# One block for node features, edge attention and last stage, with an unlooped matrix program for the edges

**Profile.** One profiled execution on the slowest core, in us unless ns is written; L12 is line 12 of the kernel. 1 busy time (PEld: TensorE's weight loads), 2 busy tenths in 40 slices (PEclk: granted clock), 3 DMA queues, 4 the chain that ended last, 5 costly groups with the idle time before them and its releaser, 6 DMA issues. The chain is left out here.

```text
span 3375.0 us, 90500 instructions
## 1 busy us (share of the span) xinstructions
PE 3091.9 (92%) x29156; PEld 2413.8 (72%) x29156; DVE 2501.9 (74%) x4470; ACT 2068.1 (61%) x3262; POOL 294.3 (9%) x361
## 2 busy tenths in 40 slices
PE   7988599999999999999947799999999999999777
PEld 4446466666666666666425699999999999999633
DVE  3666788888888888888356787777778787777676
ACT  1544444444444444444234699888889998999344
POOL 0221000000000000000044300000000000000112
PEclk8999799999999999999978899999999999999889
DMA  4444323333333333333131311111124111111233
GB/s 145 153 158 101 65 71 81 81 81 81 81 81 82 82 81 81 85 77 81 22 105 52 127 49 46 46 46 49 46 77 143 52 57 56 46 49 52 88 114 127
DMA packets 205750, 269.59 MB, mean 80 GB/s; under 512 B 12192, under 2 KB 152736, under 8 KB 203232
## 3 DMA queue, kind: packets, MB, share of 16 engines
q1 hardware_dynamic: 195808, 224.37, 21.0%
q0 software_dynamic: 9728, 41.95, 7.3%
HBM read 271.20 MB, written 62.19 MB: 99 GB/s over the span
## 5 line engine op out<-in xcount | busy, mean ns | idle before, releaser
L1437 PE MATMUL psum<-x_parts,upper 128*128 128x195 bf16 x8192 | 1189.2, 251 | 75.9 <-DVE num L1351 39.6
L1437 PE MATMUL psum<-x_parts,lower 128*128 128x130 f16 x8192 | 1188.5, 223 | 0.0
L1301 ACT ACTIVATE gate<-s_row,gate_d 128x512 int8<-128x512 f32 x1792 | 1109.7, 709 | 127.7 <-DMA s_row<-srow_dram 73.1
L1437 PEld LDWEIGHTS psum<-x_parts,upper 128*128 128x128 fp8e4 x8192 | 805.8, 98 | 68.1 <-issue 65.6
L1437 PEld LDWEIGHTS psum<-x_parts,lower 128*128 128x128 fp8e4 x8192 | 809.2, 99 | 14.0 <-issue 14.0
L487 PE MATMUL psum<-h_t,g 128*128 128x256 f16 x6144 | 679.7, 274 | 49.4 <-DVE strip L549 35.0
L487 PEld LDWEIGHTS psum<-h_t,g 128*128 x6144 | 603.3, 98 | 126.5 <-issue 50.2
L1333 DVE TENSOR_TENSOR lower<-gate,edges 128x512 int32<-128x512 int32 x512 | 352.9, 689 | 56.2 <-DMA edges<-edge_dram 18.8
L504 PE MATMUL psum<-v,prob 128*128 (+1 forms) x1024 | 389.6, 380 | 0.0
L503 PE MATMUL psum<-v,prob 128*128 (+1 forms) x1024 | 389.6, 380 | 0.0
L502 PE MATMUL psum<-v,prob 128*128 (+1 forms) x1024 | 389.6, 380 | 0.0
(11 more groups left out here) (180 smaller groups left out, 3012.5 us busy)
## 6 DMA issues: line engine op xcount, KB each, us to landing
adj<-adjT SPq DMA_DIRECT2D x256, 256.0 KB, 2.7
edges<-edge_dram SPq DMA_DIRECT2D x64, 512.0 KB, 4.2
edge_dram<-adjT POOLq DMA_DIRECT2D x32, 512.0 KB, 11.9
s_row<-srow_dram SPq DMA_DIRECT2D x64, 256.0 KB, 3.3
key_t<-keyT SPq DMA_DIRECT2D x8, 1024.0 KB, 5.8
x_tile<-x SPq DMA_DIRECT2D x32, 256.0 KB, 3.1
value_t<-valueT SPq DMA_DIRECT2D x8, 1024.0 KB, 5.5
ht_dram<-h_stage SPq DMA_DIRECT2D x16, 512.0 KB, 2.9
```

What stands on the lines that cost most here:

```text
L1301: ins = nc.scalar.activation(gate[:, c % RING, a], s_row[:, h % 2], ACT.Sign, scale=1.0, bias=node["gate_d"][:, t:t + 1, gr * GROUP + h])
L1437: return nc.tensor.matmul(psum[:, h % 2 * SUBS + s, cols], stationary, x[:, h, tile].rearrange("p q c -> p (q c)"), start=start, stop=stop ...
```

**Old kernel.**

| what | value |
| --- | --- |
| time before, median of 3 executions | 3367.2 us (3363.51 to 3369.64) |
| the profiled execution: time, span of its trace | 3376.82 us, 3375.0 us |
| TensorE matmul busy | 3091.9 us (92%) |
| VectorE busy | 2501.9 us (74%) |
| ScalarE busy | 2068.1 us (61%) |
| GpSimd busy | 294.3 us (9%) |
| edge attention: first matmul | 1932.27 us |
| edge attention: matmuls of the line 1437 | 16384 |

**Computes.**

```python
h = jnp.maximum(_layernorm(x, axis=-1), 0.0)
x = x + _L0_gnn_ref(h, key, value, adj, ...)        # first layer, not touched
h = jnp.maximum(_layernorm(x, axis=-1), 0.0)
x = x + _L1_gnn_ref(h, adj, ...)

def _L1_gnn_ref(x, adj, W, a1, a2, W1, b1, W2, b2, W3, b3, W4, b4):   # 8 heads of 64
    Wh = jnp.einsum('nf,hfd->hnd', x, W)
    e_src = jnp.einsum('hnd,hd->hn', Wh, a1)
    e_dst = jnp.einsum('hnd,hd->hn', Wh, a2)
    e = jax.nn.leaky_relu(e_src[:, :, None] + e_dst[:, None, :], 0.2)
    e = jnp.where(adj[None] > 0, e, -9e15)
    att = jax.nn.softmax(e, axis=-1)
    h = jax.nn.elu(jnp.einsum('hnm,hmd->hnd', att, Wh))
    enc = jnp.transpose(h, (1, 0, 2)).reshape(x.shape[0], -1)
    out = jax.nn.relu(enc @ W1.T + b1)
    out = jax.nn.relu(out @ W2.T + b2)
    out = jax.nn.relu(out @ W3.T + b3)
    return out @ W4.T + b4
```

**Modification.**

- Node features, edge attention and last stage share one block. Instead of the two meetings between them, each engine waits for the semaphores of those results whose buffers it uses; a dictionary `made` hands these semaphores and values on. Buffers of the stages lie over each other, so their order is changed.
- Edges and score rows of the first edge block are loaded while the features are still being made. VectorE waits in front of the edge attention until all stage buffers are stored.
- TensorE's program of the edge attention is written out for all 8 blocks of a group instead of a loop, and its waits no longer carry an increment.
- In the last stage, weights, encodings and constants are loaded and prepared once the third head of the last edge block is used; VectorE places the last head's sums among the last stage's first operations.
- ELU: the clamp at zero moves from VectorE to ScalarE (a Relu), and VectorE joins the two with one operation. VectorE splits the second layer's output before it joins the ELU of a later block.
- The last bias is added by a matmul of its own for each output tile (a row block of ones against the bias in bf16 terms) instead of by GpSimd.
- In the node features some small operations of VectorE and GpSimd stand at other places in their programs.

```diff
-def head_features(nc, sems, d, psum, x1_dram, w_half_dram, parts_dram, srow_dram, node, x_parts, words):
+def head_features(nc, sems, block, d, psum, x1_dram, w_half_dram, parts_dram, srow_dram, node, x_parts, words):
...
+        h_t = sb("h_t2", [P, BLOCKS, 2, T, 512], F16)
+        rows = sb("rows", [HEADS, 2, 512])
         w_half = sb("w_half", [P, 2, T, WIDE], F16)
         ident = sb("ident2", [P, P])
-        h_t = sb("h_t2", [P, 2, T, NODES], F16)
...
-        block = ctx.enter_context(nc.Block())
+        gate_ready, mean_copied = sem("gate_ready"), sem("mean_copied")
+        made = {}
...
-            for s in range(STAGES):
+
+            def store_stages(s0, s1):
+                for s in range(s0, s1):
+                    store_stage(s)
+
+            def store_stage(s):
                 u = 4 * s + 3
                 tiles = slice(s * T, (s + 1) * T)
                 sp.wait_ge(x1_mid, u + 1)
                 sp.wait_ge(x1_low, u + 1)
-                sp.wait_ge(columns_done, 2 + 2 * s + 2)
+                sp.wait_ge(columns_done, 2 * s + 2 + (2 if s > 5 else 0))
                 sp.dma_start(parts1[:, :, tiles], stage1[:, s % 2].rearrange("p h t k c -> p h t (k c)")).then_inc(stage_stored[s % 2], 16)
                 sp.wait_ge(x2_low, u + 1)
                 sp.dma_start(parts2[:, :, tiles], stage2[:, s % 2].rearrange("p h t k c -> p h t (k c)")).then_inc(stage_stored[s % 2], 16)
-            for par in range(2):
-                sp.wait_ge(rows_stored[par], 16 * BLOCKS // 2)
-                sp.wait_ge(stage_stored[par], 32 * STAGES // 2)
+
+            store_stages(0, 4)
+            made["store_stages"] = store_stages
...
-                pool.wait_ge(fac_cast, 3)
-                pool.wait_ge(fac_left, 3)
...
-                if u == 5:
+                if u == 24:
                     group_columns()
-                if u >= 7 and u % 4 == 3:
-                    if u == 7:
-                        stage_columns(0)
+                if u == 3:
+                    pool.wait_ge(fac_cast, 3)
+                    pool.wait_ge(fac_left, 3)
+                if u % 4 == 3:
                     stage_columns(u // 4)
...
+                    if q % 2 == 0 and 1 <= p < PAIRS - 1:
+                        shift_of(p + 1)
                     if p + 2 < PAIRS:
                         stats_of(q + 4)
-                    if q and q % T == 0:
+                    if q > T and q % T == 1:
...
-                    shift_of(p + 2)
...
+        made.update({"features": (feature_done, 2 * PAIRS), "products": ((f1_done, 2 * PAIRS), (f2_done, 2 * PAIRS)),
+                "parts": tuple((s, 2 * PAIRS) for s in (x1_high, x1_mid, x1_low, x2_high, x2_low)),
+                "columns": (columns_done, 2 + 2 * STAGES), "rows": tuple((s, 16 * BLOCKS // 2) for s in rows_stored),
+                "stages": tuple((s, 32 * STAGES // 2) for s in stage_stored),
+                "gates": (gate_ready, 1), "mean": (mean_copied, 1), "factors": (fac_done, 4), "feature_done": feature_done})
+        return made
...
                 if gr == 0:
+                    for p in range(PIECES):
+                        sp.wait_ge(made["feature_done"], 4 * (p // 2 + 1))
+                        load_edges(0, p)
+                    for stored, value in made["rows"]:
+                        sp.wait_ge(stored, value)
                     for h in range(2):
                         load_s(0, 0, h)
-                    for p in range(PIECES):
-                        load_edges(0, p)
+                    made["store_stages"](PIECES, TILES // CHUNK)
...
+            act.sem_inc(below_done, RING)
+            act.wait_ge(*made["gates"])
+            act.wait_ge(*made["features"])
...
             dve.sem_inc(cells_used, RING)
+            dve.wait_ge(*made["features"])
+            dve.wait_ge(*made["mean"])
+            dve.wait_ge(*made["columns"])
+            dve.wait_ge(*made["factors"])
+            for stored, value in made["stages"]:
+                dve.wait_ge(stored, value)
+            for done, value in made["parts"]:
+                dve.wait_ge(done, value)
             for gr in range(GROUPS):
                 heads(gr, START, (gr - 1, BLOCKS - 1, GROUP - 1) if gr else None)
                 with dve.Fori(1, BLOCKS) as b:
                     heads(gr, b, (gr, b - 1, GROUP - 1))
-            for step in range(STEPS):
-                combine(GROUPS - 1, BLOCKS - 1, GROUP - 1, step)
-            for step in range(2):
-                correct(GROUPS - 1, BLOCKS - 1, step)
+            def last_steps(k0, k1):
+
+                for k in range(k0, k1):
+                    if k < STEPS:
+                        combine(GROUPS - 1, BLOCKS - 1, GROUP - 1, k)
+                    else:
+                        correct(GROUPS - 1, BLOCKS - 1, k - STEPS)
+
+            made["last_steps"] = last_steps
...
-                wait_alone(pe, cells_done, n + 1, sems.pe)
+                pe.wait_ge(cells_done, n + 1)
...
+            pe.sem_inc(head_step, 14)
+            for done, value in (*made["products"], *made["parts"], made["columns"]):
+                pe.wait_ge(done, value)
             for gr in range(GROUPS):
 
-                with pe.Fori(0, BLOCKS) as b:
+                for b in range(BLOCKS):
                     for h in range(GROUP):
                         if gr:
                             pe.wait_ge(parts_in[h], 32)
-                        wait_alone(pe, head_step, 14 + (head_number(gr, b, h) - 2) * 7 + 2, sems.pe)
+                        pe.wait_ge(head_step, 14 + (head_number(gr, b, h) - 2) * 7 + 2)
                         for c in range(CHUNKS):
                             chunk(gr, b, h, c)
 
-
-def mlp(nc, sems, d, psum, x1_dram, enc_dram, words, mlp_in):
+        final = head_number(GROUPS - 1, BLOCKS - 1, GROUP - 1)
+        made["third_head_used"] = (cells_used, RING + final * CHUNKS)
+        made["last_head_used"] = (cells_used, RING + (final + 1) * CHUNKS)
+        made["third_head_summed"] = (head_step, 14 + (final - 1) * 7 + 2)
+        made["last_head_summed"] = (head_step, 14 + final * 7 + 2)
+        made["enc_stored"] = (enc_stored, (GROUPS - 1) * BLOCKS * SUBS * 16, SUBS * 16)
...
-            def products(out, tiles, stationary, moving):
+            def products(out, tiles, stationary, moving, fresh=True):
                 for t in range(tiles):
                     for a, b in ((0, 0), (0, 1), (1, 0)):
-                        last = nc.tensor.matmul(out, stationary(a, t), moving(b, t), start=(t == 0 and a + b == 0),
+                        last = nc.tensor.matmul(out, stationary(a, t), moving(b, t), start=(fresh and t == 0 and a + b == 0),
                                                 stop=(t == tiles - 1 and a == 1))
...
             def last_layer(b, subs):
                 pe.wait_ge(relu_low, b * 5 + 5)
+                pe.wait_ge(bias_step, 12)
                 for s in subs:
                     pe.wait_ge(out_done, b * SUBS + s + 1)
+                    nc.tensor.matmul(psum[:, 6 + s % 2, :], ones[:], b4_terms[:], start=True, stop=False)
                     products(psum[:, 6 + s % 2, :], 2, lambda a, t: a3[:, a, t, s * P:(s + 1) * P],
-                             lambda b, t: w4[:, b, t, :]).then_inc(last_done, 1)
+                             lambda b, t: w4[:, b, t, :], False).then_inc(last_done, 1)
 
             def step(i, par, half_i):
+                if i is FIRST:
+                    pe.wait_ge(*made["last_head_summed"])
...
+            pe.wait_ge(*made["third_head_summed"])
             turn(0, 0, range(4))
...
-            def exp_neg(b):
-                act.wait_ge(neg_done, b * 2 + 1)
+            def exp_neg(b, par):
+                act.wait_ge(neg_done, b + 1)
                 nc.scalar.activation(neg[:], neg[:], ACT.Exp).then_inc(exp_done, 1)
+                nc.scalar.activation(enc[par], enc[par], ACT.Relu).then_inc(exp_done, 1)
...
+            act.wait_ge(*made["third_head_used"])
...
                 nc.vector.tensor_scalar(neg[:], enc[par], 0.0, None, ALU.min).then_inc(neg_done, 1)
-                dve.wait_ge(neg_done, b * 2 + 1)
-                nc.vector.tensor_scalar(enc[par], enc[par], 0.0, -1.0, ALU.max, ALU.add).then_inc(neg_done, 1)
 
             def elu(b, par):
-                dve.wait_ge(neg_done, b * 2 + 2)
-                dve.wait_ge(exp_done, b + 1)
-                nc.vector.tensor_tensor(enc[par], enc[par], neg[:], ALU.add).then_inc(elu_done, 1)
+                dve.wait_ge(exp_done, b * 2 + 2)
+                nc.vector.scalar_tensor_tensor(out=enc[par], in0=neg[:], scalar=-1.0, in1=enc[par],
+                                               op0=ALU.add, op1=ALU.add).then_inc(elu_done, 1)
...
-                    output(i - 1, 1 - par, (0, 1))
+                    output(i - 1, 1 - par, (0, 1), half_i + par)
+                if exists(i):
+                    low(i, 2)
                 if exists(i + 2):
                     elu(i + 2, par)
```

(126 more changed lines are left out.)

15 lines of the change are left out of this document (6 added, 9 removed).

**Outcome.** Faster: a run takes 3.5% less time than it did.

| | before | after |
| --- | --- | --- |
| median time, 4 executions each | 3366.7 us | 3247.9 us |
| time of the profiled execution | 3376.82 us | 3246.12 us |
| span of its trace | 3375.0 us | 3244.3 us |

The ratio is 0.9648, 95% interval 0.9632 to 0.9665: 119 us faster. The profiled execution of before was 10 us over its median, so the two traces lie 131 us apart, not 119.

The account below looks back on a forecast made before the run. TensorE was taken to bound the edge attention and, less closely, the last stage; gains of 40 + 10 + 19 + 11 = 80 us, plus 4 for slow matmuls, gave 3283 us, range 3250 to 3315 us.

Parts of the forecast that it names:

- The loop: Edge attention: TensorE's 14 standstills are the block loop's jump, 2.8 us each; written out, all 40 us go.
- slow matmuls: Whole kernel: some microseconds come back where matmuls run slowly after a standstill; 4 us added.
- The strongest way to a slower kernel: Edge attention: written-out program stops for its instructions at every head, 64 stops of 2.8 us, 3468 us; slower: chance 0.05.
- The meeting ahead of the last stage: Behind the edge attention: weights and first ELU prepared under the last head, transposes start at once; 19 of 21 us go.
- The meeting ahead of the edge attention: Loads and meeting go, but last parts must be made and stored before VectorE writes masks; 10 of 23 us go.
- The last stage: Last stage: 18 us of waits go against 7 us of added matmuls, net 11 us.
- 18 us of waits for the second layer's low half: Last stage: of TensorE's 18.8 us wait, 18 us go, as bias leaves GpSimd and that half precedes the ELU's join.
- 7 us for the matmuls that replace that bias: Last stage: 32 more matmuls of 0.23 us each cost 7 us.

**Why the prediction was right in direction and short in size.**

**The main cause.** The kernel went from 3366.7 to 3247.9 us, and most of that is TensorE's loop over the edge blocks. With this loop alone written out, the old kernel took 3295.3 us, 78 us less than the 3373.5 us that it took beside it; with it alone put back, the changed kernel took 3326.8 us, 80 us more than the same kernel written out (3246.4 us). One jump back costs 5.7 us on average: TensorE stands still at each (52.6 us in 14 jumps in the trace before), and behind 10 of the 14 the matmuls run for some microseconds at half the granted clock.

**The loop (predicted 40 us, measured 77 us in the traces, 78 to 80 us by the times).** The mechanism was right: the stops stood at the jump and were no waits for VectorE's sums, though the profile names these. At the first jump of the trace, the sums that TensorE has to wait for by the program had ended 16 us before the stop. The step that failed is the size. The forecast counted only the stops that the profile puts down to VectorE's sums, 39.6 us. In 7 of the 14 jumps TensorE ran six matmuls and stopped again; the profile puts that down to "issue", 13.0 us. The forecast left that row out. The other 24.5 us are slow matmuls behind the stops, at a granted clock of 0.50; for slow matmuls in the whole kernel the forecast had 4 us, worked out from no row.

**Was it the jump, or the loop as such?** With two jumps in place of 14 the kernel took 3260.8 us, 14 us over the one without jumps and the same increments behind its waits (3246.4 us), and stopped at two places alone. These increments, which the change took out with the loop, cost nothing that can be measured: 3246.4 us with them, 3247.9 us without. The Trainium skill, page "Runtime: NRT & Kernel Launch", section "Instruction fetch mechanics", says that a taken branch whose target is not among the pages of instructions held forces a fetch of that page before the engine goes on. The runs agree: stops at every jump, none without jumps, and 184 packets on the instruction queue with the loop, 158 with two jumps, 150 with none. The first stop at a jump took 2.5 to 3.5 us, a second one 1.5 to 2.5 us.

**The strongest way to a slower kernel did not come.** It was feared that the written-out program would stop at every head. In 600 us of it TensorE was busy for 600.0 us.

**The meeting ahead of the last stage (predicted 19 us, measured 21 us in the traces).** TensorE stood still for 22.6 us there before and for 1.5 us after, since weights and the first ELU are prepared under the last head. No run undid this part alone; the traces show it.

**The meeting ahead of the edge attention (predicted 10 us, measured 7 us in the traces).** What remains is 16.1 us of waiting for the first mask. By the program VectorE must wait there until the last features are split and gone from the stage buffers; the last two stores were issued at 1911.3 and 1911.9 us of the trace after, and the first mask operation began at 1917.5 us. This too was read from the traces alone, as were 5 us less up to the end of the node features, which the forecast had not. In the six traces of kernels that share this part the edge attention starts between 1918.1 and 1922.1 us, so some 2 us of either number can be scatter.

**The last stage (predicted 11 us net, measured 20 us).** The forecast took 18 us of waits for the second layer's low half, caused by GpSimd's bias, against 7 us for the matmuls that replace that bias. The cause named was right: with the bias back on GpSimd and the bias matmuls gone, the kernel took 3267.6 us, 20 us more, and the last stage 176.0 us against 177.0 us in the old kernel. With the 7 us of matmuls that it saves (an estimate, 32 of 0.23 us), GpSimd's bias costs some 27 us.

The size was wrong, as with the loop. From before to after TensorE's idle time in this stage fell by 14.6 us and its busy time by 5.7 us, although the added matmuls take those 7 us. By that estimate some 13 us of slow matmuls went, which the sum did not have. With the bias put back into the changed kernel, the 19 us came in another way: 22.6 us more idle time and 3.3 us less busy time, so that slow matmuls were only some 4 us. Why the old kernel lost more of its time in this stage to slow matmuls is not shown; the bias was not moved alone in the old kernel.

The forecast also gave weight to the new order, in which VectorE splits the second layer's output ahead of the ELU's join. That was wrong: with GpSimd's bias there, the kernel took 3267.6 us with the new order and 3267.8 us with the old one. An operation of VectorE with both inputs in SBUF that comes while GpSimd adds is held until GpSimd is done: the split took 4.18 us instead of 0.69 us in one order, the join 4.75 us instead of 2.28 us in the other. What the order is worth without GpSimd's bias was not tried. The Trainium skill, page "SBUF — State Buffer", section "Who interferes with whom", says that a VectorE instruction with two inputs in SBUF contends with a GpSimd instruction that reads SBUF, that the ports they share are an exclusive lock, and that the order of issue decides who blocks. The traces agree: the split began 0.86 us after GpSimd's add and ended 0.54 us after the add did.

**The sum.** In the traces 77 + 21 + 7 + 20 + 5 = 130 us, 131 us with unrounded numbers; the medians of the times lie 119 us apart, since the profiled execution of before was 10 us over its median. The forecast of 84 us was short of the 131 us above all by the slow matmuls, some 37 us (24.5 and some 13) where it had 4, and by the 13 us of second stops; 5 us came from ahead of the edge attention. The two meetings came out at 28 us where it had 29, 10 and 19 being off in opposite directions, and the waits of the last stage at 15 us where it had 18.

**What to carry to other kernels.**

When an engine that bounds a stage loops over a long body, look at its waits at the pass boundaries by time, not by the name of the releaser: here one jump stood in two rows under two names, and its price was the stops plus the slow matmuls behind them, 5.7 us on average where the largest row said 2.8 us. Any stop on TensorE's path that brings the clock down should be priced from the trace up to the first matmul at full rate. A small operation moved to GpSimd is not free when VectorE works on two SBUF operands beside it; here 32 extra matmuls of 0.23 us were cheaper than 8 GpSimd adds to which the profile put down no wait.

**What the runs showed of the hardware that was not expected.**

- One jump can stop TensorE twice: 2.9 us, then six matmuls, then 1.9 us. It did so at all 7 jumps of the first group and at none of the second, before and with the loop put back; with one jump in each group it was again the first group's alone. A jump of the first group cost 7.2 us before, one of the second 3.8 us. Why the groups differ stays open.
- A jump with one stop alone, of 2.7 to 3.2 us, had the slow clock behind it in some cases and not in others. In the second group the clock averaged 0.86 over 12 us at three jumps of seven and 1.00 at the other four, before and with the loop put back. The length of the stop does not tell them apart: with the loop put back, stops of 3.18 us kept 1.00, and one of 2.82 us did not.
- A held VectorE operation shows as a longer operation (4.18 us), not as idle time with a releaser; in the trace before, no wait is put down to GpSimd's adds.
